# A two-layer graph network: the softmax stage over sorted edges rebuilt

**Profile.** How to read it: one execution, slowest core, us unless ns; L and a number is a source line. 1 busy time by engine, 2 the same in 40 slices (tenths; PEclk the granted TensorE clock), 3 DMA queues, 4 the chain that set the end, 5 groups by cost and what they waited for, 6 DMA issues and landing times. The chain is left out here.

```text
span 6089.4 us, 110155 instructions
## 1 busy us (share of the span) xinstructions
PE 4375.7 (72%) x23633; PEld 3461.3 (57%) x23830; DVE 4120.2 (68%) x7504; ACT 1601.1 (26%) x3277; POOL 3380.6 (56%) x3489
## 2 busy tenths in 40 slices
PE   3765777777777777100599956888888888888887
PEld 3654666666666666100488853666666666666665
DVE  7764565565665655148999975777777777777774
ACT  2420111111111111000366632333333333333332
POOL 1237777777777777300000000777777777777772
PEclk9987888888888888655799988999999999999998
DMA  9834555555555554990000032555555555545556
GB/s 270 314 106 110 138 137 137 139 136 138 135 139 138 136 139 137 56 50 0 0 0 0 0 88 72 139 139 140 138 142 139 140 140 139 141 138 140 139 137 99
DMA packets 1028468, 725.53 MB, mean 119 GB/s; under 512 B 763322, under 2 KB 846068, under 8 KB 1028316
## 3 DMA queue, kind: packets, MB, share of 16 engines
q1 hardware_dynamic: 685932, 391.40, 28.6%
q0 software_dynamic: 131616, 276.04, 16.4%
q10 hardware_dynamic: 210896, 57.82, 4.0%
HBM read 563.05 MB, written 161.88 MB: 119 GB/s over the span
## 5 line engine op out<-in xcount | busy, mean ns | idle before, releaser
L1066 POOL DMA_INDIRECT g_q<-q_d,g_rec x1664 | 1688.6, 1015 | 1812.0 <-DMA g_lrow<-low_row_d 1313.9
L572 POOL DMA_INDIRECT rec_d<-rec,place x1568 | 1562.6, 997 | 478.1 <-issue 477.8
L1183 PE MATMUL g_hp<-pw,g_mix 128*128 x3328 | 938.9, 405 | 301.5 <-DVE g_q L1092 273.1
L1103 DVE TENSOR_TENSOR agg<-agg,g_ap 128x256 f32 x1664 | 697.6, 419 | 573.4 <-PE g_ap L1194 317.9
L660 PE MATMUL lk<-tab_sd,low 128*128 128x196 f32 x3136 | 1048.6, 421 | 0.0
L1183 PEld LDWEIGHTS g_hp<-pw,g_mix 128*128 128x128 f32 x3328 | 566.5, 189 | 666.7 <-issue 622.4
L1147 ACT ACTIVATE g_hid<-g_q 128x512 f32<-128x512 f32 x832 | 523.7, 629 | 1501.4 <-DVE g_q L1092 1183.9
L1194 PE MATMUL g_ap<-g_hid,g_oh 128*128 128x256 f32 x3328 | 878.2, 386 | 24.7 <-DVE agg L1103 7.7
L608 DVE TENSOR_REDUCE rank<-equal 128x4 f32<-128x512 bf16 x392 | 254.9, 682 | 832.8 <-ACT equal L554 824.8
L554 ACT ACTIVATE equal<-rk,minus_two 128x512 bf16<-128x512 f32 x392 | 253.2, 684 | 1843.7 <-DMA rec_d<-rec,place 1618.1
L1194 PEld LDWEIGHTS g_ap<-g_hid,g_oh 128*128 128x128 f32 x3328 | 599.0, 190 | 175.7 <-issue 104.6
(11 more groups left out here) (222 smaller groups left out, 4413.3 us busy)
## 6 DMA issues: line engine op xcount, KB each, us to landing
low_row<-rows_d SPq DMA_DIRECT2D x392, 256.0 KB
rec_d<-pad SPq DMA_DIRECT2D x64, 936.0 KB, 5.6
g_rec<-rec_d SPq DMA_DIRECT2D x208, 288.0 KB
rec<-in_ea ACTq DMA_DIRECT2D x196, 256.0 KB
hx_row<-rows_d SPq DMA_DIRECT2D x392, 98.0 KB
g_lrow<-low_row_d SPq DMA_DIRECT2D x208, 128.0 KB
g_q<-q_d,g_rec POOLq DMA_INDIRECT x1664
rec_d<-rec,place POOLq DMA_INDIRECT x1568
```

Of the source, the lines that this page charges most:

```text
L572: pool.indirect_dma_start(rec_d, bass.IndirectOffsetOnAxis(ap=place[0:n, at, j:j + 1], axis=0), rec[0:n, at, j, :], None).then_inc(s_sc[at ...
L1066: pool.indirect_dma_start(qg[:, par, j, :], None, q_d, bass.IndirectOffsetOnAxis(ap=rec[:, par, j, F_IDX:F_IDX + 1].bitcast(I32), axis=0)) ...
L1103: v.tensor_tensor(to, to, ap[j // 2 % 2][:, j % 2 * HID:(j % 2 + 1) * HID], ALU.add).then_inc(s_agg, 1)
L1183: mm = pe.matmul(hp[u][:, k * HID:(k + 1) * HID], mix[:, par, 2 * u + k, :], pw[:, bass.ds(b[k], 1), :].rearrange("p o f -> p (o f)"), sta ...
```

**Starting point.**

| what | us |
|---|---|
| median of 3 runs | 6097.63 |
| profiled execution, its own time | 6091.23 |
| its span in the trace | 6089.4 |

**Reference program.**

```python
# 6250 nodes x 128, 200000 edges (src, dst), 64 edge attributes
h = relu(layernorm(x))
# L0: attention; the softmax runs over all edges of one src (row)
hw = (h @ W).reshape(N, 4, 32)
alpha = leaky_relu(s_src[row] + s_dst[col], 0.2)          # 4 heads
m = maximum(segment_max(alpha, row), 0)
ex = exp(alpha - m[row])
denom = segment_sum(ex, row) + (E - deg)[:, None] * exp(-m)
out = segment_sum((ex / denom[row])[:, :, None] * hw[col], col) + bias
x = x + out
# L1: edge MLP on the new x
h = relu(layernorm(x))
msg = relu(concat([h[row], h[col], edge_attr]) @ W1 + b1) @ W2 + b2
x = x + segment_sum(msg, row)
```

**Modification.** The head rows are scattered at the start of the softmax stage instead of the start of the scatter stage. A slot with a degree other than zero is the first of its src, so the flags for the scans come from the head rows, and the two small loads of neighbouring keys fall away. The 28-byte fields of the records are loaded in four quarters of the slots, and the leaky ReLU and the forward maximum run quarter by quarter. A scan is made once per direction; what is carried over from other partitions is put in afterwards with one multiply-and-combine per head, through masks of the first run and the last run of each partition; forward and backward carries go through one exchange. The reciprocal of the denominator is exp(-ln(x)) on ScalarE with one Newton step on VectorE. The digits of dst are made in the first stage and stored in the record in place of dst and the full src; padding slots get -1e30 in the attention fields.

```diff
...
 EPS = 1e-5
 SLOPE = 0.2
-F_SD, F_KEY, F_LOW, F_DST, F_IDX, REC = ED, ED + 4, ED + 5, ED + 6, ED + 7, ED + 8
+F_SD, F_LOW, F_DLOW, F_DHIGH, F_IDX, REC = ED, ED + 4, ED + 5, ED + 6, ED + 7, ED + 8
 FILL = 26
 HF = HEADS + 1
 HALF_ROW = 32
 HG = G // 2
 LK = HF * NB
 R_FINE, R_DST, R_END, ROWS = NB + 8, NB + 24, 2 * NB + 24, 6
-BIG = 3.0e38
+BIG, FAR = 3.0e38, -1.0e30
 assert TILES % (2 * FILL) == 0 and NG == 4 * NB and R_END <= P and NGS % 2 == 0 and TILES % 4 == 0 and EDGES == (NG - 1) * GE + LAST * G
...
         wgt = sb("wgt", [P, HEADS, NB], F32)
         s_go = sem("pool_begun")
+        heads_kept = top.enter_context(ExitStack())
+        head = sb("head", [P, NB, HF], F32, heads_kept)
+        head_i = sb("head_i", [P, NB], I32, heads_kept)
+        s_heads = sem("heads_scattered")
+
         with ExitStack() as edges:
  above = sb("above", [P, P], F32, edges)
  iota_g = sb("iota_g", [P, P, G], BF16, edges)
...
  dst_i = sb("dst_i", [P, NG, G], I32, edges)
  meta = sb("meta", [P, NG, G, 3], F32, edges)
  tab_sd = sb("tab_sd", [P, HEADS, NB], F32, edges)
- head = sb("head", [P, NB, HF], F32, edges)
- head_i = sb("head_i", [P, NB], I32, edges)
  tot = sb("tot", [P, NB], F32, edges)
  base = sb("base", [P, NB], F32, edges)
  digit = sb("digit", [P, 1], F32, edges)
...
          for k, of in enumerate((src_t, dst_t)):
              sp.dma_start(flat_i[:, k, :], of.rearrange("(p c) -> p c", p=P)).then_inc(s_flat, 16)
          sp.dma_start(dst_i[:, :, :], dst_v).then_inc(s_flat, 16)
-         sp.wait_ge(s_pad, 2)
+         sp.wait_ge(s_pad, 3)
          for k in range(8):
              n = TILES * HF // 8
              sp.dma_start(head_d[0:SLOTS, :].rearrange("(p c) f -> p (c f)", p=P)[:, k * n:(k + 1) * n],
...
          pool.memset(zero[:, :], 0.0).then_inc(s_pad, 1)
          pool.memset(tot[:, :], 0.0).then_inc(s_tot, 1)
          pool.wait_ge(s_iota, 4)
-         pool.memset(pad[:, :, F_KEY:F_DST + 1], -1.0).then_inc(s_pad, 1)
+         pool.memset(pad[:, :, F_SD:F_SD + HEADS], FAR).then_inc(s_pad, 1)
+         pool.memset(pad[:, :, F_LOW:F_IDX], -1.0).then_inc(s_pad, 1)
          def add(it):
              for k in range(FOUR):
...
          v.tensor_scalar(bits[:, 0, :], src_p, P - 1, None, ALU.bitwise_and)
          link(v.tensor_scalar(bits[:, 1, :], src_p, 7, None, ALU.arith_shift_right))
          v.tensor_copy(low_src[:, :, :].rearrange("p g j -> p (g j)"), bits[:, 0, :])
-         v.tensor_copy(meta[:, :, :, 1].rearrange("p g j -> p (g j)"), bits[:, 0, :])
-         v.tensor_copy(meta[:, :, :, 0].rearrange("p g j -> p (g j)"), src_p)
+         v.tensor_copy(meta[:, :, :, 0].rearrange("p g j -> p (g j)"), bits[:, 0, :])
          link(v.tensor_copy(high_src[:, :, :].rearrange("p g j -> p (g j)"), bits[:, 1, :]))
          v.tensor_scalar(above[:, :], iota[:, :], part[:, 0:1], None, ALU.is_gt)
...
          v.tensor_tensor(cent[:, :, :], xs[:, :, :], col(st[:, 1, :], P, NB, D), ALU.subtract).then_inc(s_cent, 1)
          v.wait_ge(s_flat, 48)
-         v.tensor_copy(meta[:, :, :, 2].rearrange("p g j -> p (g j)"), dst_i[:, :, :].rearrange("p g j -> p (g j)"))
+         dst_p = dst_i[:, :, :].rearrange("p g j -> p (g j)")
+         v.tensor_scalar(bits[:, 0, :], dst_p, P - 1, None, ALU.bitwise_and)
+         link(v.tensor_scalar(bits[:, 1, :], dst_p, 7, None, ALU.arith_shift_right))
+         v.tensor_copy(meta[:, :, :, 1].rearrange("p g j -> p (g j)"), bits[:, 0, :])
+         link(v.tensor_copy(meta[:, :, :, 2].rearrange("p g j -> p (g j)"), bits[:, 1, :]))
          s_of, d_of = flat_i[:, 0, :], flat_i[:, 1, :]
          v.tensor_scalar(bits[:, 0, :], s_of, 7, None, ALU.arith_shift_right)
          v.tensor_scalar(bits[:, 1, :], s_of, 4, 7, ALU.arith_shift_right, ALU.bitwise_and)
...
      s_hx, s_low, s_tab = sem("digits_ready"), sem("low_onehot_ready"), sem("table_ready")
      s_rk, s_eq, s_rank = sem("digits_matched"), sem("equal_ready"), sem("rank_ready")
      s_lk, s_red, s_rec = sem("looked_up"), sem("lookup_reduced"), sem("record_ready")
-     s_heads, s_m2, s_lb = sem("heads_scattered"), sem("minus_two_ready"), sem("load_begun")
+     s_m2, s_lb = sem("minus_two_ready"), sem("load_begun")
      block = ctx.enter_context(nc.Block())
      @block.sync
...
      @block.gpsimd
      def _(pool):
-         for a in range(NB):
-             pool.indirect_dma_start(head_d, bass.IndirectOffsetOnAxis(ap=head_i[:, a:a + 1], axis=0),
-                                     head[:, a, :], None).then_inc(s_heads, 16)
-
          def scatter(g, at):
              pool.wait_ge(s_rec, g + 1)
              pool.wait_ge(s_ea[at], (g - at) * 4 + 16)
...
                                          rec[0:n, at, j, :], None).then_inc(s_sc[at], 16)
          quads(pool, scatter, NG)
-         pool.wait_ge(s_heads, 16 * NB)
          for at in range(DEEP):
              pool.wait_ge(s_sc[at], 4 * G * NG)
...
              one = bass.ds(g, 1)
              if not first(g, DEEP):
                  v.wait_ge(s_sc[at], (g - at) * (4 * G))
-             v.tensor_copy(rec[:, at, :, F_KEY:F_DST + 1], meta[:, one, :, :].rearrange("p o j f -> p (o j) f"))
+             v.tensor_copy(rec[:, at, :, F_LOW:F_IDX], meta[:, one, :, :].rearrange("p o j f -> p (o j) f"))
              v.tensor_copy(rec[:, at, :, F_IDX].bitcast(I32), dst_i[:, one, :].rearrange("p o j -> p (o j)"))
              v.wait_ge(s_red, g * NBANK + NBANK)
              v.tensor_copy(rec[:, at, :, F_SD:F_SD + HEADS], look[:, par, :, 1:HF])
...
  al = sb("al", [P, HEADS, S], F32, soft)
  low_dst = sb("s_low_dst", [P, S], BF16, soft)
  high_dst = sb("s_high_dst", [P, S], BF16, soft)
+ minus_low = sb("e_minus_low", [P, S], F32, soft)
  with ExitStack() as ctx:
+     CH = 4
+     SC = S // CH
      hd = sb("hd", [P, S, HF], F32, ctx)
      sc = sb("sc", [P, HEADS, S], F32, ctx)
...
      fwd = sb("fwd", [P, S + 1], F32, ctx)
...
      lowrow = sb("lowrow", [P, S], BF16, ctx)
...
      tps = [pb(f"carry{k}", ctx) for k in range(3)]
...
+     s_in = [sem(f"fields_loaded{k}") for k in range(CH)]
+     s_hd, s_ch, s_e0 = sem("heads_loaded"), sem("softmax_chain"), sem("carry_zeroed")
      s_endr, s_endt, s_carr, s_cart = sem("ends_ready"), sem("ends_turned"), sem("carry_ready"), sem("carry_turned")
...
+     s_mr, s_exp = sem("max_taken"), sem("exp_ready")
+     s_dn, s_ln, s_r0 = sem("denominator_ready"), sem("log_ready"), sem("first_reciprocal_ready")
+     s_lr, s_ls, s_ld = sem("lowrow_ready"), sem("lowrow_stored"), sem("dst_digits_ready")
      block = ctx.enter_context(nc.Block())
      recs = rec_d.rearrange("(p c) f -> p c f", p=P)
+     LOW, DLOW, DHIGH = F_LOW - F_SD, F_DLOW - F_SD, F_DHIGH - F_SD
      @block.sync
      def _(sp):
...
+         for k in range(CH):
+             sp.dma_start(fld[:, k * SC:(k + 1) * SC, :], recs[:, k * SC:(k + 1) * SC, F_SD:F_IDX]).then_inc(s_in[k], 16)
          sp.wait_ge(s_lr, 1)
          sp.dma_start(low_row_d.rearrange("(p c) -> p c", p=P), lowrow[:, :]).then_inc(s_ls, 16)
          sp.wait_ge(s_ls, 16)
+     @block.gpsimd
+     def _(pool):
+         for a in range(NB):
+             pool.indirect_dma_start(head_d, bass.IndirectOffsetOnAxis(ap=head_i[:, a:a + 1], axis=0),
+                                     head[:, a, :], None).then_inc(s_heads, 16)
+
      @block.tensor
      def _(pe):
...
+         def turned(k, both):
              pe.wait_ge(s_endr, k + 1)
...
+             mm = pe.transpose(tps[0][0:HEADS, 0:P], ends[:, 0, :], ident[:, :])
+             if both:
+                 mm = pe.transpose(tps[1][0:HEADS, 0:P], ends[:, 1, :], ident[:, :])
+             mm.then_inc(s_endt, 1)
+
+         def back(k, both):
              pe.wait_ge(s_carr, k + 1)
...
+             mm = pe.transpose(tps[2][:, 0:HEADS], carT[:, 0, 0:P], ident[0:HEADS, 0:HEADS])
+             if both:
+                 mm = pe.transpose(tps[2][:, HEADS:2 * HEADS], carT[:, 1, 1:P + 1], ident[0:HEADS, 0:HEADS])
+             mm.then_inc(s_cart, 1)
+
+         turned(0, True)
+         for k in range(3):
+             turned(k + 1, k > 0)
+             back(k, k > 0)
      @block.scalar
      def _(act):
...
+         act.wait_ge(s_heads, 16 * NB)
+         act.dma_start(hd[:, :, :], head_d[0:SLOTS, :].rearrange("(p c) f -> p c f", p=P)).then_inc(s_hd, 16)
+         for k in range(CH):
+             act.wait_ge(s_in[k], 16)
+             at = slice(k * SC, (k + 1) * SC)
+             act.activation(low_dst[:, at], fld[:, at, DLOW], ACT.Copy)
+             act.activation(high_dst[:, at], fld[:, at, DHIGH], ACT.Copy)
+             act.activation(minus_low[:, at], fld[:, at, DLOW], ACT.Copy, scale=-1.0).then_inc(s_ld, 1)
+         for h in range(HEADS):
+             act.wait_ge(s_mr, h + 1)
+             act.activation(al[:, h, :], al[:, h, :], ACT.Exp)
+             act.activation(sc[:, h, :], sc[:, h, :], ACT.Exp, scale=-1.0).then_inc(s_exp, 1)
+         for h in range(HEADS):
+             act.wait_ge(s_dn, h + 1)
```

(195 more changed lines are left out.)

2 lines of the change are left out of this document (removed).

**Forecast.** GpSimd was taken to bound the scatter stage; in the softmax stage loads the first 151 us, VectorE the next 291. Savings of 43 + 131 - 4 = 170 us gave 5928 us, range 5895 to 5970.

**After the run.** New time over old: 0.9714, so faster.

The changed kernel takes 5923.4 us (median of 8 runs, 5914.9 to 5929.43) against 6097.2 us before; the ratio is 0.9714, 95% interval 0.9704 to 0.9725, so 2.9% or 174 us faster. The profiled execution took 5926.18 us, its span in the trace is 5924.3 us.

The account below looks back on a forecast made before the run.

Parts of the forecast that it names:

- VectorE keeps GpSimd fed: Scatter stage: VectorE, with a group ready every 6 to 8 us against GpSimd's 10, doesn't starve it after the earlier start.
- 43 us less about 4 us for added work in the first stage: Scatter stage starts about 43 us earlier without the head rows; extra digit work in the first stage gives back about 4.
- The forward maximum: Softmax stage: add, leaky ReLU and forward scan end near 174 us into the stage.
- the last quarter: Softmax stage: the last quarter of the field load put at 155 us into the stage.
- half of the add, leaky ReLU and forward scan: Softmax stage: of these passes, 12.1, 7.3 and 14.2 us, half is hidden.
- the head rows, put at about 100 us into the stage: Softmax stage: head rows take 49 times 1.26 us, 62 us, and their load lands near 100 us.
- What follows the forward maximum: Softmax stage: backward scan, exchange, corrections, subtraction, product, sum, scans, wait and Newton step, 138 us with small steps.
- VectorE's wait for Ln and Exp: Softmax stage, after the sum's scans: the wait for Ln and Exp, 5 us.
- The Newton step: Softmax stage: the Newton step takes 31 us where the reciprocal took 41.8 us.
- the corrections: Softmax stage: first-run and last-run corrections, 7.3 us each, twice.
- The way to a slower kernel: Softmax stage: head scatters at some 5 us instead of 1.26, flags near 260 us, kernel about 6105 us; chance of slower 0.03.

**Why the prediction was right.**

The forecast was 5928 us, 5895 to 5970; measured were 5923.4 us, 174 us less than before. The largest cause is that VectorE now works while the fields are still being loaded, 68 us. Two others follow it, 62 and 40 us.

**VectorE works beside the field load instead of behind it: 68 us.** With the same kernel, but VectorE held until all fields were there, the softmax stage took 377.8 us instead of 309.8 and the kernel 5995.1 us, with VectorE's work 229 us long in both. Of it, 26 us hang on the four quarters: with one load for all fields the stage took 335.7 us (one run). The head rows' load has a queue of its own for this; before, on the fields' queue, its issue was held for 137 us, and no run put it back there.

**VectorE has 62 us less to do, 229 instead of 291.** One scan and a correction in place of two scans is 24 us of it: with the second scans put back the stage took 334.2 us. The reciprocal is 4 us of it: with VectorE's own reciprocal put back the stage took 314.2 us (one run). No run undid the rest, about 33 us. The trace of before shows 21 of these: the wait for two Exp in a row, 11.65 us, and the digits of dst at the end of the stage, 9 us.

```profile
2819.77 1.03 DVE L809 TENSOR_SCALAR dg<-dg 128x1664 f32<-128x1664 f32 x1 [11.65 <-ACT sc L735]
...
2951.63 1.68 DVE L820 CAST hd<-fld 128x1664 int32<-128x1664 f32 x1
...
2958.56 1.67 DVE L824 CAST s_high_dst<-hd 128x1664 bf16<-128x1664 int32 x1
2960.80 0.06 DVE L855 MEMSET e_one_col<- 128x1 f32 x1 [0.57 <-PEq L684]
```

After, VectorE doesn't wait there, since ScalarE follows head by head, and ScalarE converts the digits under the load. The remaining dozen is put down to smaller steps by reading the traces alone, such as flags from the head rows and the degree, which is no longer spread by two scans of its own (3.6 us each). The softmax stage became 132.5 us shorter in all; the 2.6 us besides these two causes are loads done earlier, at 148.5 us into the stage instead of 151.1.

**GpSimd begins to scatter records 40 us earlier.** It issues indirect DMAs one behind the other through the whole scatter stage, 0.96 us each and 0.30 us between, so what stands in front of the first record moves the end of the stage. Before, 49 scatters of head rows stood there, and the first record went out at 473.8 us though it was ready at 430; after, it goes at 433.8 us, ready at 432.8. From there to the end of the stage it took 2044.5 us, before 2044.7, so VectorE keeps GpSimd fed, as was forecast. With the head scatters alone put back, the first record went out 44.9 us later and the kernel took 5964.8 us, while the softmax stage, freed of them, became only 1.3 us shorter. The forecast was 43 us less about 4 us for added work in the first stage; the trace shows 40.0 in sum. The added digit work of dst is in it: the record is ready 2.7 us later than before.

In the softmax stage the number came out nearer than its terms, which is luck: two errors of 14 and 12 us cancelled. The forward maximum was forecast to be done 174 us into the stage, and was done at 160. About half of these 14 us is that the last quarter landed at 148.6 us and not 155. The other half is that the forecast left 19 us of work behind that landing, since it counted half of the add, leaky ReLU and forward scan as still to do; with quarters it was the last quarter's share, 9.3 us, and VectorE came to it 2.2 us after the landing. There was time for the other three quarters because the head rows, put at about 100 us into the stage, landed at 81: their 49 scatters took 62 us, their load was issued 5 us behind the last of them and landed 13 us later.

What follows the forward maximum was put at 138 us and took 150. The step that was mis-sized most is VectorE's wait for Ln and Exp, put at 5 us: it took 11.1 us. In it VectorE waits for the end of four Ln, a table load of 1.28 us and the first Exp. ScalarE writes the logarithm into a tile in which one head's values lie 20 bytes apart; four Ln took 12.16 us and four Exp there 12.56, about 3.1 us each, where one head's contiguous Exp takes 1.59 us. If each took 1.59 us, the wait would be about 4.5 us, the end of the last Ln, the table load and one Exp; this is an estimate from these durations, and no run laid the tile out contiguously. The Newton step, 33.5 us for 31, has the same strided operands. The other 3 us or so are in the corrections (7.54 us for 7.3), the products and small steps. The Trainium skill, "SBUF — State Buffer", section "Door 1: The DMA port swizzle", says that accesses which step past a 16-byte line pay a penalty; the rows agree for ScalarE's Exp and for VectorE's elementwise work (3.2 against 1.9 us), not for the scan, which takes 3.6 us with contiguous and with 20-byte data.

The way to a slower kernel, head scatters held up at 5 us each by the saturated field load (a price that stood in no row), did not come: in the trace all 49 head scatters are issued 0.96 us long and 0.30 us apart between 2478.9 and 2540.5 us, with the DMA engines busy all the while.

**What to carry to other kernels.**

Where one engine issues item after item through a whole stage, what is queued in front of its first real item moves the end of the stage, here by 40 us; put it into a stage in which that engine is idle, and check what waits for it there. Where a stage begins with a long load, look first for work that needs only a part of it: that was the largest gain here. A scan with a carry need not be run again: a mask of the first run times the carry, combined in one instruction per head, cost half of the second scan here (7.5 us against 14.4 for four heads), and the two masks 10.2 us once. Before trading a slow instruction for a chain over two engines, add the wait for the other engine and the layout it writes to: 41.8 us of reciprocal and 7.1 us of product became 11.1 us of wait and 33.5 us of steps, a gain of 4 us.

**What the runs showed of the hardware.**

- A load of long rows (33 KB per partition) issued from another queue into the middle of a saturated load of 28-byte pieces is hardly slowed: 13.0 us from issue to landing beside the fields, in three slices of 260 to 392 GB/s. In the kernel before, where it ran alone behind the fields, it moved between 2656 and 2668 us, at 289 to 422 GB/s in four stretches of 3 us. The fields pay for it: those three slices moved 4.38 MB, of which 4.26 MB are the head rows, and the last quarter landed at 148.6 us, where before the queue was held for 137 us by the fields alone.
- Exp, Ln and Exp in turn cost three table loads of 1.28 us here: one at 2629.49 us ahead of the first Exp and one at 2683.13 us ahead of Ln, while ScalarE had nothing else to do, and one at 2749.55 us between Ln and Exp, in VectorE's wait. The Trainium skill, "ScalarE: Activation LUTs", section "Table sets: the hidden batching unit", says that one set holds both functions, so that Ln and then Exp need one load; this trace shows a load between them all the same, so the time here goes by the trace.
- The same code outside the change took 2044 to 2052 us from the first record to the end of the scatter stage (seven traces; of the record only some fields differ), and 2499 to 2508 us in the last stages, from trace to trace. A difference of a few us is therefore read from one stage, not from the whole kernel.
